# Second layer's products as half-precision pairs in a fused attention and LoRA-expert block

## The edit

The pieces of W_base (wb), router and LoRA-A (wra) and LoRA-B (lb), the turned block zT and the turned hidden values hwT become half-precision pairs; the number of matmuls stays. So that the base and the LoRA-B products can add into one bank, they take one common power of two, made by a new stage "ffn" from sums of squares of the three weights; the second layer norm's epsilon and the bias are scaled by it, and the router's logits are scaled back in sp. The identity is added to W_base in a step of its own ("one"), the bounds need all three weights fetched earlier, and GpSimd multiplies each piece by its scale ahead of its residual. The bias keeps its float32r matmul. The steps of the last twelve tiles have a new order, and some steps of the earlier ones move by a few places.

```diff
+UP = 1024.0
+HW_DOWN = 2.0 ** -19
...
-    ("x", 0, 0), ("Q", 0, 3), ("turn", "C"), ("x", 0, 3), ("Q", 0, 2), ("K_lo", 0), ("warm", 26, 1), ("wv", 0, 0), ("factor", "C"), ("S", 0, 0),
+    ("K_lo", 0), ("x", 0, 0), ("Q", 0, 3), ("turn", "C"), ("x", 0, 3), ("Q", 0, 2), ("warm", 26, 1), ("wv", 0, 0), ("factor", "C"), ("S", 0, 0),
...
-    ("wo", 7, 3), ("W", 51, 0), ("PV", 52, 0), ("S", 54, 0), ("S", 54, 1), ("W", 51, 1), ("exp", 54, 0), ("Q", 14, 1), ("exp", 54, 1), ("S", 54, 2),
...
-    ("wo", 7, 3), ("W", 51, 0), ("PV", 52, 0), ("S", 54, 0), ("S", 54, 1), ("W", 51, 1), ("exp", 54, 0), ("Q", 14, 1), ("exp", 54, 1), ("S", 54, 2),
...
-    ("rest", 57, 1), ("exp", 58, 0), ("exp", 58, 1), ("rest", 57, 0), ("exp", 58, 2), ("inv", 58, 0), ("S", 59, 0), ("exp", 58, 3), ("S", 59, 1),
-    ("S", 59, 2), ("inv", 58, 1), ("fetch", "wb", 0), ("bias",), ("K", 15), ("norm", 58, 0), ("PV", 56, 0), ("W", 55, 0), ("rest", 58, 0),
...
-    ("ht", 6), ("R", 7), ("base", 7, 0, 3), ("sp", 7), ("F", 5), ("ht", 7), ("base", 7, 3, 4), ("F", 6), ("F", 7), ("st2", 5), ("st2", 6),
-    ("fin", 4), ("st2", 7), ("fin", 5), ("fin", 6), ("fin", 7),
...
+    ("S", 54, 0), ("S", 54, 1), ("exp", 54, 1), ("W", 51, 0), ("W", 51, 1), ("exp", 54, 0), ("wo", 7, 3), ("PV", 52, 0), ("Q", 14, 1), ("S", 54, 2),
...
+    ("S", 56, 2), ("fetch", "wb", 1), ("W", 53, 2), ("S", 56, 3), ("W", 53, 3), ("exp", 56, 0), ("S", 57, 0), ("fetch", "wb", 2), ("fetch", "wb", 0),
+    ("one", 2), ("S", 57, 1), ("exp", 56, 2), ("W", 54, 0), ("fetch", "wb", 3), ("exp", 56, 3), ("S", 57, 2), ("inv", 56, 1), ("norm", 56, 1),
+    ("rest", 56, 1), ("W", 54, 1), ("W", 54, 2), ("inv", 56, 0), ("exp", 57, 0), ("exp", 57, 2), ("W", 54, 3), ("one", 1), ("PV", 55, 0), ("one", 0),
+    ("norm", 56, 0), ("rest", 56, 0), ("PV", 55, 1), ("exp", 57, 1), ("PV", 55, 2), ("S", 57, 3), ("inv", 57, 0), ("one", 3), ("most", "r", 0),
+    ("S", 58, 0), ("PV", 55, 3), ("S", 58, 1), ("exp", 57, 3), ("most", "b", 0), ("S", 58, 2), ("inv", 57, 1), ("norm", 57, 1), ("S", 58, 3),
+    ("bits", "ffn"), ("Q", 15, 0), ("W", 55, 0), ("exp", 58, 2), ("turn", "ffn"), ("rest", 57, 1), ("norm", 57, 0), ("factor", "ffn"),
+    ("exp", 58, 1), ("rest", 57, 0), ("exp", 58, 3), ("S", 59, 0), ("S", 59, 1), ("exp", 58, 0), ("S", 59, 2), ("inv", 58, 1), ("lb",), ("Q", 15, 3),
+    ("inv", 58, 0), ("norm", 58, 0), ("rest", 58, 0), ("K", 15), ("exp", 59, 1), ("W", 55, 1), ("exp", 59, 0), ("PV", 56, 0), ("PV", 57, 0),
+    ("wra",), ("exp", 59, 2), ("inv", 59, 0), ("norm", 58, 1), ("W", 55, 2), ("W", 55, 3), ("S", 59, 3), ("norm", 59, 0), ("rest", 58, 1), ("bias",),
+    ("Q", 15, 2), ("exp", 59, 3), ("Q", 15, 1), ("W", 56, 0), ("rest", 59, 0), ("inv", 59, 1), ("PV", 57, 1), ("W", 56, 1), ("S", 60, 0),
+    ("W", 56, 2), ("S", 60, 1), ("exp", 60, 0), ("norm", 59, 1), ("S", 60, 2), ("PV", 58, 0), ("exp", 60, 1), ("S", 60, 3), ("PV", 58, 1),
+    ("rest", 59, 1), ("wb", 1), ("inv", 60, 0), ("S", 61, 0), ("exp", 60, 3), ("W", 57, 0), ("norm", 60, 0), ("W", 56, 3), ("exp", 60, 2),
+    ("PV", 58, 2), ("rest", 60, 0), ("exp", 61, 0), ("wb", 0), ("W", 57, 1), ("S", 61, 1), ("S", 61, 2), ("st1", 0), ("W", 57, 2), ("W", 57, 3),
...
+    ("F", 4), ("ht", 6), ("base", 7, 0, 3), ("sp", 7), ("F", 5), ("st2", 5), ("ht", 7), ("F", 6), ("base", 7, 3, 4), ("F", 7), ("st2", 6),
+    ("fin", 4), ("fin", 5), ("st2", 7), ("fin", 6), ("fin", 7),
...
-SQUARED = [("q", 0), ("x", 1)]
+LAST = [("b", 0), ("r", 0), ("l", 0)]
+STAGES["ffn"] = LAST
+
+SQUARED = [("q", 0), ("x", 1)] + LAST
...
-        hwT = [sb("hwT_hi", [128, 2, 128], f32r), sb("hwT_lo", [128, 2, 128], f32r)]
+        hwT = [sb("hwT_hi", [128, 2, 128], f16), sb("hwT_lo", [128, 2, 128], f16)]
...
-        wras = sb("wra", [128, 2, 544], f32r)
+        wras = sb("wra", [128, 2, 544], f16)
...
+        wbs = sb("wb", [128, C, 2, 512], f16)
...
-        lbs = sb("lb", [128, 2, 512], f32r)
-        lb = [lbs[:, 0, :], lbs[:, 1, :]]
-        zT = [sb("zT_hi", [128, 2, 512], f32r), sb("zT_lo", [128, 2, 512], f32r)]
+        odd = sb("odd", [128, 2 * HG * 512], f16)
+        lbs = sb("lb", [128, 2, 1024], f16)
+        lb = [lbs[:, 0, 0:512], lbs[:, 1, 0:512]]
+        zT = [sb("zT_hi", [128, 2, 1024], f16), sb("zT_lo", [128, 2, 1024], f16)]
...
-            if name in ("wra", "wb", "lb"):
-                return None
+            if name in ("wb", "lb"):
+                return (base_scale if name == "wb" else lb_scale)[:, :], "ffn"
+            if name == "wra":
+                c = COLUMN["r", 0]
+                return scale_of[:, c:c + 1], "ffn"
...
-                    if name == "wb":
-
-                        pool.wait_ge(*fetched("wb", *key))
-                        diagonal = raw_of(name, key)[:, 128 * key[0]:128 * (key[0] + 1)]
-                        eng.tensor_tensor(out=diagonal, in0=diagonal, in1=ident[:, :], op=ALU.add).then_inc(sems["with_one"], 1)
                     pool.wait_ge(*done("hi", name, *key))
                     whole = raw_of(name, key)
-                    if scale:
-                        if first_readers(name, *key):
-
-                            whole = times[:, len(kept) % 2, :]
-                            if len(kept) > 1:
-                                pool.wait_ge(*done("lo_pool", *kept[-2]))
-                            kept.append((name, *key))
-                        pool.wait_ge(*done("scales", scale[1]))
-                        eng.tensor_scalar(whole, raw_of(name, key), scale[0], None, ALU.mult).then_inc(sems["scaled"], 1)
-                        pool.wait_ge(*done("scaled", name, *key))
-                    eng.tensor_tensor(out=lo, in0=whole, in1=hi if scale else hi.bitcast(f32),
-                                      op=ALU.subtract).then_inc(sems["lo_pool"], 1)
+                    if first_readers(name, *key):
+
+                        whole = times[:, len(kept) % 2, :]
+                        if len(kept) > 1:
+                            pool.wait_ge(*done("lo_pool", *kept[-2]))
+                        kept.append((name, *key))
+                    pool.wait_ge(*done("scales", scale[1]))
+                    eng.tensor_scalar(whole, raw_of(name, key), scale[0], None, ALU.mult).then_inc(sems["scaled"], 1)
+                    pool.wait_ge(*done("scaled", name, *key))
+                    eng.tensor_tensor(out=lo, in0=whole, in1=hi, op=ALU.subtract).then_inc(sems["lo_pool"], 1)
+                elif name == "one":
+
+                    c, = key
+                    pool.wait_ge(*fetched("wb", c))
+                    diagonal = raw_of("wb", (c,))[:, 128 * c:128 * (c + 1)]
+                    eng.tensor_tensor(out=diagonal, in0=diagonal, in1=ident[:, :], op=ALU.add).then_inc(sems["with_one"], 1)
...
-                            act.wait_ge(*done("Q", NU - 1, h))
-                    if scale:
-                        act.wait_ge(*done("scales", scale[1]))
-                        made = eng.activation(hi, raw_of(name, key), ACT.Copy, scale=scale[0])
-                    else:
-                        made = eng.activation(hi, raw_of(name, key), ACT.Copy)
-                    made.then_inc(sems["hi"], 1)
+                            act.wait_ge(*done("Q", NU - 3, h))
+                    act.wait_ge(*done("scales", scale[1]))
+                    eng.activation(hi, raw_of(name, key), ACT.Copy, scale=scale[0]).then_inc(sems["hi"], 1)
                 elif name == "most" and key in SQUARED:
 
                     for piece in most_pieces(*key):
                         act.wait_ge(*fetched(*piece))
-                    n = SQUARED.index(key)
-                    eng.activation(p16[:, 2048 * n:2048 * (n + 1)], most_input(*key), ACT.Square, scale=SMALL,
+                    if key in LAST:
+                        waste = {"b": times[:, :, :].rearrange("p a n -> p (a n)"), "r": rl[:, :, :].rearrange("p a n -> p (a n)"),
+                                 "l": hw[:, :, :].rearrange("p a n -> p (a n)")}[key[0]].bitcast(f16)
+                    else:
+                        n = SQUARED.index(key)
+                        waste = p16[:, 2048 * n:2048 * (n + 1)]
+                    if key[0] == "b":
+                        for c in range(C):
+                            act.wait_ge(*done("with_one", c))
+                        for piece in in_times:
+                            act.wait_ge(*done("lo_pool", *piece))
+                    eng.activation(waste, most_input(*key), ACT.Square, scale=SMALL,
                                    accum_out=rowmax[:, COLUMN[key]:COLUMN[key] + 1]).then_inc(sems["squares"], 1)
...
+                    act.wait_ge(*done("scales", "ffn"))
+                    eng.activation(bb64[:, :], bb[:, :], ACT.Copy, scale=bias_scale[:, :]).then_inc(sems["bb64_hi"], 1)
                 elif name == "K_hi":
...
-                    eng.activation(zT[0][:, k % 2, :], psum("zt", k)[:, :], ACT.Copy).then_inc(sems["zT_hi"], 1)
```

(121 more changed lines are left out.)

7 lines of the change are left out of this document (removed), and 60 rows, old and new, of tables (FIRST_STEPS, LAST_STEPS, NEXT_STEPS).

## The program it belongs to

```python
x = hidden_states                                   # (2, 512, 512) float32
q = x @ Wq  (32 heads of 128);  k = x @ Wk, v = x @ Wv  (8 heads of 128, each used by 4 query heads)
probs = softmax(where(causal, q k^T * 128**-0.5, -inf))
x = layernorm(x + (probs v) @ Wo)                   # first layer
base_out = x @ W_base.T + b_base                    # second layer
weights = sparsemax(x @ W_router.T + b_router)      # 8 experts
h = einsum('bsd,edr->bser', x, lora_A)              # rank 16
expert_out = einsum('bser,bse,ero->bso', h, weights, lora_B)
x = layernorm(x + base_out + expert_out)
```

## The kernel as it stood

| | before |
|---|---|
| time, median of 3 runs | 677.57 us (676.77 to 678.48) |
| time of the profiled execution | 676.88 us |
| span of its profile | 675.1 us |
| TensorE matmul busy | 666.2 us (99%) |
| VectorE busy | 526.3 us (78%) |
| ScalarE busy | 413.4 us (61%) |
| GpSimd busy | 249.2 us (37%) |
| chain that ended last | TensorE 95%, VectorE 2% |

### Its profile

How to read it: one execution, slowest core, us unless ns; L and a number is a source line. 1 busy time by engine, 2 the same in 40 slices (tenths; PEclk the granted TensorE clock), 3 DMA queues, 4 the chain that set the end, 5 groups by cost and what they waited for, 6 DMA issues and landing times.

```text
span 675.1 us, 11595 instructions
## 1 busy us (share of the span) xinstructions
PE 666.2 (99%) x3716; PEld 362.2 (54%) x3716; DVE 526.3 (78%) x1708; ACT 413.4 (61%) x1075; POOL 249.2 (37%) x240
## 2 busy tenths in 40 slices
PE   8999999999999999999999999999999999999996
PEld 5655455454555555455555555455555545456675
DVE  3889778876897678866897678867887678789775
ACT  3796574666657665666657665666657665766222
POOL 1686860166013750166013750166013630051121
PEclk9999999999999999999999999999999999999999
DMA  9447365445914376334915285344824244654302
GB/s 302 151 110 172 70 166 109 77 66 103 224 36 91 55 180 110 71 71 94 233 34 94 48 187 111 65 76 88 195 48 93 49 77 94 127 110 78 79 32 78
DMA packets 200780, 71.81 MB, mean 106 GB/s; under 512 B 169744, under 2 KB 192784, under 8 KB 200720
## 3 DMA queue, kind: packets, MB, share of 16 engines
q1 hardware_dynamic: 199376, 70.04, 48.7%
q10 hardware_dynamic: 1344, 1.05, 0.5%
HBM read 27.02 MB, written 2.10 MB: 43 GB/s over the span
## 4 chain that ended last, share of the span: by engine, by line
PE 95%; DVE 2%; DMA 1%; POOL 1%; ACT 1%; issue 0%; POOLq 0%; DVEq 0%
PE bank L1203 25%; PE bank L1154 21%; PE bank L1193 15%; PE bank L1178 13%; PE bank L1166 6%; PE bank L1134 4%; PE bank L1235 3%; PE bank L1147 2%; PE bank L1137 2%; PE bank L1117 1%; PE bank L1246 1%; PE bank L1258 1%; DMA raw<-in_wq 1%; PE bank L1223 1%; PE bank L1127 1%; DVE qT L888 0%
## 5 line engine op out<-in xcount | busy, mean ns | idle before, releaser
L717 POOL TENSOR_SCALAR raw<-raw,scale_of 128x512 f32<-128x512 f32 x74 | 118.3, 1599 | 303.4 <-ACT wk L778 192.0
L992 DVE CUSTOM_DVE_ANT_0 pr<-bank,mask,back_of 128x32 f32<-128x32 f32 (+15 forms) x256 | 125.0, 495 | 60.4 <-PE bank L1178 59.6
L826 ACT ACTIVATE pr<-pr,mx 128x256 f32<-128x256 f32 (+15 forms) x256 | 131.0, 513 | 59.3 <-DVE mx L992 58.5
L1154 PE MATMUL bank<-xT,wq 128*128 128x512 f16 x720 | 164.4, 379 | 0.0
L835 ACT ACTIVATE p<-pr,ri 128x32 f16<-128x32 f32 (+15 forms) x256 | 118.5, 511 | 47.4 <-DVE ri L1003 47.2
L1012 DVE SCALAR_TENSOR_TENSOR p<-pr,ri,p 128x448 f16<-128x448 f32 (+15 forms) x256 | 125.9, 536 | 19.4 <-ACT p L835 18.1
L1193 PE MATMUL bank<-pT,v 128*128 128x512 f16 x480 | 123.2, 379 | 0.3 <-issue 0.2
L1178 PE MATMUL bank<-kT,qT 128*128 128x32 f16 (+15 forms) x768 | 122.1, 279 | 0.9 <-DVE qT L888 0.9
L1154 PEld LDWEIGHTS bank<-xT,wq 128*128 128x128 f16 x720 | 70.1, 98 | 81.8
L1178 PEld LDWEIGHTS bank<-kT,qT 128*128 128x128 f16 x768 | 67.7, 98 | 57.7 <-issue 1.6
L1203 PE MATMUL bank<-wo_odd,oT 128*128 128x512 f16 x384 | 95.9, 380 | 0.0
(11 more groups left out here) (132 smaller groups left out, 715.3 us busy)
## 6 DMA issues: line engine op xcount, KB each, us to landing
raw<-in_wo SPq DMA_DIRECT2D x32, 256.0 KB, 3.5
raw<-in_wq SPq DMA_DIRECT2D x30, 256.0 KB, 3.8
raw<-in_wk SPq DMA_DIRECT2D x8, 256.0 KB, 3.6
raw<-in_wv SPq DMA_DIRECT2D x8, 256.0 KB, 4.1
y<-in_x SPq DMA_DIRECT2D x1, 2048.0 KB, 12.9
pT<-p SPq DMA_TRANSPOSE x128, 3.6
out<-y SPq DMA_DIRECT2D x8, 256.0 KB, 2.0
pT<-in_xT SPq DMA_DIRECT2D x6, 256.0 KB, 7.7
```

Source lines behind the costliest of these rows:

```text
L717: eng.tensor_scalar(whole, raw_of(name, key), scale[0], None, ALU.mult).then_inc(sems["scaled"], 1)
L826: eng.activation(pr[:, t % 2, h, 0:w], pr[:, t % 2, h, 0:w], ACT.Exp, bias=mx[:, k:k + 1], scale=-1.0, accum_out=rs[:, k:k + 1]).then_inc( ...
L992: eng.tensor_tensor_reduce(out=pr[:, t % 2, h, 0:w], in0=psum("S", t, h)[:, 0:w], in1=mask[:, 0:w], scale=score_scale(t), scalar=BIG, op0= ...
L1154: made = eng.matmul(out, wq[:, g % 2, w, h, c * 128:(c + 1) * 128], xT[:, x, c, b * 512:(b + 1) * 512], start=c == 0 and w + x == 0, stop= ...
```

## Measured

New time over old: 0.9962, so close to no change.

| | before | after |
|---|---|---|
| median time | 677.64 us (8 runs, 676.58 to 678.48) | 675.02 us (8 runs, 673.60 to 677.01) |
| ratio after / before | | 0.9962, 95% interval 0.9949 to 0.9975 |
| profiled execution | 676.88 us, span 675.1 us | 673.60 us, span 671.8 us |

What follows compares the result with a forecast made beforehand. The prediction took TensorE to bound the kernel: 677.57 - 3.6 (products) - 0.4 (tail) + 0.3 (turning matmuls) + 0.3 (softmax steps held up) = 674.2 us, with a range of 672.4 to 676.6.

Steps and rivals of the forecast that it cites:

- a saving on TensorE counts nearly in full: Up to about 667 us TensorE is busy without gaps; other engines' work counts only if TensorE comes to wait for it.
- The price of the products: Second layer's products on TensorE, eight tiles: base saves 1.5 us, router and LoRA-A 1.7, LoRA-B 0.4; 3.6 us in all.
- three turning matmuls: Small matmuls added to TensorE by the change, claimed to cost below 0.3 us.
- 0.3 us for steps of softmax held up by VectorE: Between 570 and 615 us the scale chain can hold softmax steps up on busy VectorE; 0.3 us allowed.
- the tail: At the kernel's end, one statistics pass moves ahead of VectorE's last residual, into its idle time; worth about 0.4 us.
- the other side: Scale chain and new order starve TensorE over 4 us, 590 to 630 us; about 678.5 us. Slower by over 0.3%: chance 0.06.

Runs made afterwards that it cites:

- second profile: The changed kernel run again with no edit: median 674.79 us of 5 runs, ratio 0.9961 to the kernel before; this profile's span is 674.1 us.

## Looking back

### Why the prediction was right in the main, and where its terms missed

**The main cause.** The forecast was 674.2 us, faster, and the measured median is 675.02 against 677.64 us, a ratio of 0.9962 (0.9949 to 0.9975). The gain comes from TensorE's own time on the second layer's products. With the operand types alone put back to float32r, and the new order and the scale kept, the kernel took 678.79 us, 3.8 us above the changed one. With the new order alone in the old kernel it took 677.94 us, a ratio of 1.0002 (0.9993 to 1.0011). In the traces the stretch from the last query products to the end took 86.8 to 86.9 us in four profiles with half-precision pairs and 90.3 and 90.9 us in two with float32r pairs (0.53 us of the 90.9 is a wait for a transfer, in one profile alone).

**TensorE bounds the change.** The forecast said that a saving on TensorE counts nearly in full. That was right: it was busy for 666.2 of 675.1 us before and 663.1 of 671.8 after, so that 3.1 us of busy time and 3.3 us of span went together, although the three other engines took on 3.5, 5.2 and 10.2 us.

**The price of the products.** The forecast took the half-precision rate from the Wo products beside them (six in 1.29 us) and multiplied by columns: twelve base products 2.77 to 2.58 us, router and LoRA-A 0.91 to 0.69, LoRA-B 0.70 to 0.65, 3.6 us in all. Measured: 2.60, 0.70 and 0.65, 3.4 us in all. The narrow router products, 1632 of the 9,312 columns that change their type in a block, give half of the gain. The weight loads changed too. In views of the profile they stand as engine PEld. Before (line, operation, count, then busy us and mean ns):

```profile
L1246 PEld LDWEIGHTS bank<-wra,zT_hi 128*128 128x128 f32 x32 | 6.0, 189 | 0.5
L1235 PEld LDWEIGHTS bank<-wb,zT_lo 128*128 128x128 f32 x32 | 6.0, 188 | 1.4
```

and after:

```profile
L1303 PEld LDWEIGHTS bank<-wra,zT_hi 128*128 128x128 f16 x32 | 3.1, 98 | 1.0
L1292 PEld LDWEIGHTS bank<-wb,zT_lo 128*128 128x128 f16 x32 | 3.1, 98 | 3.8
```

A load takes 188 ns as float32r and 98 ns as half-precision. The step from one short matmul to the next changed with it. The timeline of a router block (start us, us, engine, line) before:

```profile
663.86 0.34 PE L1246 MATMUL bank<-wra,zT_hi 128*128 128x272 f32 x1
663.91 0.19 PEld L1246 LDWEIGHTS bank<-wra,zT_lo 128*128 128x128 f32 x1
664.04 0.23 PE L1246 MATMUL bank<-wra,zT_lo 128*128 128x136 f32 x1
```

and after:

```profile
659.99 0.28 PE L1303 MATMUL bank<-wra,zT_hi 128*128 128x272 f16 x1
659.99 0.10 PEld L1303 LDWEIGHTS bank<-wra,zT_lo 128*128 128x128 f16 x1
660.11 0.22 PE L1303 MATMUL bank<-wra,zT_lo 128*128 128x136 f16 x1
```

From the 272-column matmul to the next it is 0.18 us before and 0.12 after. That the slower load causes the longer step of the short matmuls is inferred; no run changed the load alone. For the base products it can't be the load's length alone: their step went from 231 to 217 ns (2.77 and 2.60 us for twelve), longer than either load, and why the float32r step is longer stays open. The Trainium skill, TensorE: Matmul & The Clock Gate, section "Weight-path perf modes", has a fast weight load for 128 weights of a type other than FP32, with about twice the speed measured. The loads here fit that (188 against 98 ns) if float32r counts as FP32, which is inferred.

**The scale chain.** The forecast priced three turning matmuls below 0.3 us and allowed 0.3 us for steps of softmax held up by VectorE. The matmuls cost 0.16 us (three starts 0.055 us apart), and no wait of TensorE in the changed kernel is due to the chain: TensorE was busy without a gap from 560 to 584 us, where the scale is made. With fixed powers in its place the kernel took 674.62 us, 0.2 to 0.4 us less, within the noise. The step that missed is the place of the risk: the 0.3 us were set aside for waits caused by the scale's work, and the wait that did come, 0.27 us at 585 us, is there without the scale as well and belongs to the new order. That the two are of one size is luck.

**The new order and the tail.** The forecast gave the tail 0.4 us for the statistics pass moved ahead of the last residual, and charged the order nothing. The tail gave 0.3 us (7.8 to 7.5 us from the end of block 5's LoRA-B product to the end of the span). Adding the epsilon from a tile takes 0.06 us more, three times in the chain; with the new order alone, where the epsilon is a constant, the same stretch took 7.4 us. The order took 0.27 us back at one place. It is seen in the changed kernel's timeline:

```profile
584.94 1.25 PE L1211 MATMUL bank<-xT,wq 128*128 128x512 f16 x5 [0.27 <-DVE y L1083]
```

The query products wait for a bank that VectorE frees by adding into y. All five other profiles with the new order have this wait, also the one with no scale at all, and the kernel before doesn't. So the tail's gain and this wait nearly cancel, and the kernel with the new order alone shows no difference that can be measured (ratio 1.0002).

**The 0.8 us between forecast and median.** No term of the sum is wrong by that much. 0.2 us is the products, 0.1 the tail, 0.27 the order's wait; against them stand 0.3 us set aside for the scale's waits that weren't used and 0.1 us of the turning matmuls, so that about 0.1 us is left. The rest can't be told from the scatter: the forecast's ratio, 0.9950, lies at the edge of the measured interval (0.9949 to 0.9975), single executions of one and the same kernel lie 0.5% apart (673.6 to 677.0 us), and the two profiles of the changed kernel differ by 2.3 us in span, of which 1.45 us arise in the first 11 us.

**Against the other side.** The forecast's rival was that a nearly full VectorE starves TensorE for over 4 us between 590 and 630 us. It didn't: VectorE was busy for 8.8 to 9.5 us of each 10 there, and TensorE for 10.00 of 10.00 us in all four windows.

### What to carry to other kernels

Where TensorE never waits, price a change of type by the start-to-start time of its matmuls in the chain, not by their listed duration (the base products here are listed at 380 against 393 ns, and start 217 against 231 ns apart), and look at the narrow ones too: the router products are the smaller part here and gave half of the gain. A newly ordered schedule should be timed alone with the old arithmetic; here it was worth nothing, though it came in one change with the part that paid. Before two profiles are subtracted, line them up at a common mark behind the start: spans of the same kernel differed by 2.3 us, the last 86.8 us by 0.07.

### What the runs showed of the hardware

The first matmuls run at about half their later rate, and the moment of the rise differs from one execution to the next. Windows of the kernel before, the changed kernel and its second profile, in this order (stretch, length, busy us and number of TensorE's matmuls, then of its weight loads, VectorE, ScalarE and GpSimd; then the granted clock):

```profile
2.20:4.00 1.80, 1.80 (x9) 1.80 (x10) 0.00 (x0) 1.29 (x2) 1.40 (x15) 1.00 0.80 219
4.00:6.00 2.00, 2.00 (x14) 2.00 (x13) 0.69 (x1) 0.20 (x1) 0.06 (x1) 1.00 1.06 376
```

```profile
4.00:6.00 2.00, 2.00 (x17) 1.99 (x16) 0.69 (x1) 0.20 (x1) 0.08 (x1) 1.00 1.08 378
```

```profile
4.00:6.00 2.00, 2.00 (x12) 2.00 (x11) 0.69 (x1) 0.20 (x1) 0.08 (x1) 1.00 1.05 372
```

A window counts every matmul that overlaps it, so the steps are read from the starts of the weight loads. They are 0.21 us apart at first in all three, and 0.11 us apart from 5.5 us on in the kernel before and from 5.0 us on in the changed kernel; in its second profile they are still 0.21 us apart at 6.4 us. One such load takes 0.33 us in the slow phase and 0.19 us behind it. Over all seven profiles the 25 matmuls took 4.29 to 5.38 us. The granted clock is given as 1.00 in all these windows, so it doesn't show the slow phase at the start. The Trainium skill, TensorE: Matmul & The Clock Gate, section "The HAM clock gate (the "warmup" mystery)", says that the engine starts at 1.2 GHz and rises to 2.4 GHz, at a moment that varies by run. The steps (0.21 and 0.11 us) agree with a doubling and the spread of 1.1 us with the variation; that the clock is what changed isn't shown by a row here, as the granted clock reads 1.00 throughout.

The wait of a product with V near 70 us is a second source of scatter: in two profiles of the changed kernel it was none and 0.51 us. Its cause wasn't tried.
